# A gated delta rule: the triangular inverse's blocks moved in narrow transfers, its turns on VectorE, and v's convolution taps on GpSimd

## The chip, the cores and the metric

The kernel runs on one core of a Trainium2 chip. The metric is the device time of one execution in microseconds (us).

## The reference

A layer of four parts on x of shape (4, 256, 256): softmax attention, a mixture of experts, a gated delta rule with 32 heads, and the same mixture again. The change is in the delta rule:

```python
q, k, v = conv over time (4 taps, per channel) of the projections of x
q, k = l2norm(q) * DK ** -0.5, l2norm(k)
def step(S, q_t, k_t, v_t, g_t, b_t):
    S = S * exp(g_t)
    delta = (v_t - k_t @ S) * b_t
    S = S + outer(k_t, delta)
    return S, q_t @ S
o = o * rsqrt(mean(o * o) + EPS) * norm_weight * sigmoid(z)
return o @ w_out.T
```

## The kernel before

The delta rule goes over 16 pairs of heads, in chunks of 128 tokens; the recurrence within a chunk becomes a solve with a unit triangular matrix, whose 64x64 diagonal blocks are inverted. For each pair, the 64x64 blocks of all four batches and of both chunks and heads (NG = 4 groups q) go out to DRAM, their 16x16 diagonal blocks come back as `small_L`, VectorE inverts these row by row, and the result goes through DRAM into `TB`. Two joins (16 to 32, 32 to 64) then make the 64x64 inverses `TT` on TensorE; each turns the inverse first (`turn`, a multiplication by the unit matrix, copied from PSUM by ScalarE to `TN`), multiplies (`join`, masked by VectorE) and subtracts (`delta`). While pair p is solved (`recur`), the products of pair p+1 and the projections and convolutions of pair p+2 are made; in `invert` of pair p+1 its own inversion alternates with pair p+2's turns to tokens. Each engine has its own program, and all order comes from semaphores.

Of the kernel before, what the change touches and what calls it, by code (L numbers as in the profile page):

```python
# [13 lines left out]
P = 128  # L14
# [961 lines left out]
PER = D // BLK  # L976
SMALL_STEPS = 2 * (BLK - 1) + 1
NG = 4
# [3 lines left out]
def stage_delta(k, I_):  # L982
# [11 lines left out]
    with semaphores(nc) as take, ExitStack() as ctx:  # L994
# [176 lines left out]
        conv_v = sb("conv_v", [P, B, T])  # L1171
        w_gated = sb("w_gated", [P, H])
# [22 lines left out]
        joined = sb("joined", [P, NG, B, D])  # L1195
        rows_of = sb("rows_of", [P, NG, B, D])
# [19 lines left out]
        conv_step = [sem(f"conv_step{j}") for j in range(3)]  # L1216
# [18 lines left out]
        image_zero = sem("image_zero")  # L1235
        image_L_out = sem("image_L_out")
# [5 lines left out]
        TN_in_psum = sem("TN_in_psum")  # L1242
# [36 lines left out]
        C = [PS[:, 4 + q, 0:B * D].rearrange("p (b t) -> p b t", b=B) for q in range(NG)]  # L1279

        image_L, image_T = k.images
# [4 lines left out]
        with nc.Block() as block:  # L1286

            @block.sync
            def _(sp):
# [3 lines left out]
                def send_blocks(n, par):  # L1293

                    if n > 0:
                        sp.wait_ge(small_L_loaded, n * PER * 16)
                    sp.wait_ge(both_done, (n + 1) * 2 * NG)
                    for h, half in enumerate(HALVES):
                        sp.dma_start(image_L[h].rearrange("x j i -> j x i"),
                                     LT[half, par, :, :, half].rearrange("p q b t -> p (q b) t"))\  # L1300
                            .then_inc(image_L_out, 16)
                    sp.wait_ge(image_L_out, (n + 1) * 2 * 16)
                    if n > 0:
                        sp.wait_ge(small_done, n * SMALL_STEPS)
                    for blk in range(PER):
                        rows, part = slice(blk * BLK, (blk + 1) * BLK), slice(32 * blk, 32 * (blk + 1))
                        sp.dma_start(small_L[part, :, :], image_L[:, :, rows, rows].rearrange("h x j i -> (h x) j i"))\
                            .then_inc(small_L_loaded, 16)

                def fetch_blocks(n):  # L1310

                    sp.wait_ge(small_done, (n + 1) * SMALL_STEPS)
                    if n > 0:
                        sp.wait_ge(TB_loaded, n * 2 * 16)
                    for blk in range(PER):
                        rows, part = slice(blk * BLK, (blk + 1) * BLK), slice(32 * blk, 32 * (blk + 1))
                        sp.dma_start(image_T[:, :, rows, rows].rearrange("h x j i -> (h x) j i"), small_T[part, :, :])\
                            .then_inc(small_T_out, 16)
                    sp.wait_ge(small_T_out, (n + 1) * PER * 16)
                    if n > 0:  # L1320
                        sp.wait_ge(TT_done, ((n - 1) * NL + 1) * NG)
                    for h, half in enumerate(HALVES):
                        sp.dma_start(TB[half, :, :, :].rearrange("p q b t -> p (q b) t"),
                                     image_T[h].rearrange("x j i -> j x i")).then_inc(TB_loaded, 16)

                sp.dma_start(image_T.rearrange("h x j i -> (h x j i)").rearrange("(p n) -> p n", p=P),
                             I_["zeros"][:, 0:2 * NG * B * D * D // P]).then_inc(image_zero, 16)
# [4 lines left out]
                sp.wait_ge(image_zero, 16)  # L1332
# [13 lines left out]
            def _(pe):  # L1346
                def project(p, par, m):

                    j, half = m // 2, m % 2
# [28 lines left out]
                def to_tokens(p, par, m):  # L1378

                    j, half = m // 2, m % 2  # L1380
                    pe.wait_ge(conv_step[j], (p + 1) * TAPS)
# [40 lines left out]
                def turn(p, lv, q):  # L1422

                    if lv == 0:
                        pe.wait_ge(TB_loaded, (p + 1) * 2 * 16)
                        if p > 0:
                            if q < 2:
                                pe.wait_ge(o_first_done, (p - 1) * 2 + q + 1)
                            else:
                                pe.wait_ge(o_tok_done, (p - 1) * 2 + q - 1)  # L1430
                    else:
                        pe.wait_ge(TT_done, (p * NL + lv - 1) * NG + q + 1)
                    inv = TB if lv == 0 else TT
                    for b in range(B):
                        for half in HALVES:
                            last = pe.matmul(C[q][half, b, :], inv[half, q, b, :], ident2[half, :],  # L1436
                                             start=True, stop=True)
                    last.then_inc(TN_in_psum, 1)

                def join(p, par, lv, q):  # L1440

                    pe.wait_ge(TN_done, (p * NL + lv) * NG + q + 1)
                    for b in range(B):
                        for half in HALVES:
                            last = pe.matmul(C[q][half, b, :], LT[half, par, q, b, half], TN[half, q, b, :],  # L1445
                                             start=True, stop=True)
                    last.then_inc(join_in_psum, 1)

                def delta(p, lv, q):

                    pe.wait_ge(joined_done, (p * NL + lv) * NG + q + 1)
                    inv = TB if lv == 0 else TT
                    for b in range(B):
                        for half in HALVES:
                            last = pe.matmul(C[q][half, b, :], joined[half, q, b, :], inv[half, q, b, :],  # L1455
                                             start=True, stop=True)
                    last.then_inc(delta_in_psum, 1)

                def invert(n, par, after_n, behind):
                    for q in range(NG):  # L1460
                        turn(n, 0, q)
                    for q in range(NG):
                        join(n, par, 0, q)
                        if after_n:
                            to_tokens(n + 1, 1 - par, q)
# [4 lines left out]
                    for q in range(NG):  # L1470
                        turn(n, 1, q)
# [168 lines left out]
            def _(act):  # L1640
                def copy_projected(p, m):
                    j, half = m // 2, m % 2
                    if m % 2 == 0 and p > 0:
                        act.wait_ge(conv_step[j], p * TAPS)
# [16 lines left out]
                def first_tap(p, par, j):  # L1661
# [5 lines left out]
                    elif p >= 2:  # L1667
                        act.wait_ge(seen_in_psum, (p - 1) * 2)
                    act.wait_ge(pad_done, p * 6 + 2 * j + 2)
                    nc.scalar.activation(conv_of(par, j), pad[:, j, :, TAPS - 1:TAPS - 1 + T], ACT.Copy,  # L1670
                                         scale=w_pair[:, par, w0:w0 + 1]).then_inc(conv_step[j], 1)
# [7 lines left out]
                def copy_turned(n, lv, q):  # L1679
                    act.wait_ge(TN_in_psum, (n * NL + lv) * NG + q + 1)  # L1680
                    nc.scalar.copy(TN[:, q], C[q]).then_inc(TN_done, 1)  # L1681

                def invert(n, after_n, behind):
                    for q in range(NG):
                        copy_turned(n, 0, q)
# [3 lines left out]
                    for q in range(NG):  # L1689
                        copy_turned(n, 1, q)  # L1690
# [11 lines left out]
                def recur(p, par):  # L1702
# [30 lines left out]
                    start_conv(0)  # L1733
                    run_ahead(2, 3)
                    for hd in range(2):
                        copy_u(p, 2 + hd)
                    start_conv(1)
                    run_ahead(4, 5)
                    start_conv(2)
# [17 lines left out]
                for j in range(3):  # L1757
                    copy_projected(0, 2 * j)
                    copy_projected(0, 2 * j + 1)
# [5 lines left out]
                for j in range(3):  # L1765
                    copy_projected(1, 2 * j)
                    copy_projected(1, 2 * j + 1)
# [11 lines left out]
            def _(dve):  # L1779
# [63 lines left out]
                def small_start(n):  # L1843

                    dve.wait_ge(small_L_loaded, (n + 1) * PER * 16)
                    if n > 0:
                        dve.wait_ge(small_T_out, n * PER * 16)
# [12 lines left out]

                def mask_join(n, lv, q):
                    dve.wait_ge(join_in_psum, (n * NL + lv) * NG + q + 1)
                    nc.vector.tensor_tensor(joined[:, q], C[q], bc(off_mask[:, lv, :], 1, B), ALU.mult)\
                        .then_inc(joined_done, 1)

                def take_delta(n, lv, q):
                    dve.wait_ge(delta_in_psum, (n * NL + lv) * NG + q + 1)
                    inv = TB if lv == 0 else TT
                    nc.vector.tensor_tensor(TT[:, q], inv[:, q], C[q], ALU.subtract).then_inc(TT_done, 1)  # L1869

                def invert(n, par, after_n, behind):
                    for q in range(NG):
                        mask_join(n, 0, q)
                        if after_n:
                            if q == 1:
# [3 lines left out]
                    for q in range(NG):  # L1879
                        take_delta(n, 0, q)  # L1880
                    if after_n:
# [23 lines left out]
                def recur(p, par):  # L1905
# [45 lines left out]
                    convolve(2, 1, 2, 3)  # L1951
# [16 lines left out]
                for j in range(3):  # L1968
# [13 lines left out]
                for j in range(3):  # L1982
                    for step in range(1, TAPS):
                        conv_tap(1, 1, j, step)
                invert(0, 0, True, False)
# [9 lines left out]
            def _(pool):  # L1995
# [43 lines left out]

                def norm_out(p, par):  # L2040
# [31 lines left out]
                pool.memset(pad[:, :, :, :], 0.0).then_inc(pads_zero, 1)  # L2072
                for q in range(NG):
                    make_g_tri(0, q)
                lengths(0, 0)
                begin(0)
                lengths(1, 1)
                for p in range(NP):
                    n = p + 1
                    if n < NP:  # L2080
                        begin(n)
                    norm_out(p, p % 2)
# [4 lines left out]
def build(nc, I_, out):  # L2087
# [5 lines left out]
    k.images = [nc.dram_tensor(f"image{i}", [2, NG * B, D, D], F32).ap() for i in range(2)]  # L2093
# [109 lines left out]
```

## Time and profile before

| | |
|---|---|
| time, median of 3 runs | 1606.86 us (1605.01 to 1608.8) |
| profiled execution | 1611.44 us, span 1609.7 us |
| PE, DVE, ACT, POOL busy | 82%, 58%, 32%, 30% |
| first and last start of a turn of TB (L1436) | 451.6 and 1420.2 us |
| DMA, mean over the span | 49 GB/s, 165307 packets, 139509 of them under 512 B |

PE is TensorE's matmuls, PEld its weight loads, DVE VectorE, ACT ScalarE, POOL GpSimd, SP SyncE, SPq the queue of transfers that SP issues. The profiled execution is one run of its own; its span is what the shares refer to. L1436 is line 1436 of the kernel. In a row, an operation reads "out<-in", and the time in brackets is how long its engine had been idle before it, with what ended that.

### The profile page before, as it was taken

How to read it: one execution, taken by the hardware profiler on the slowest of the kernel's cores; microseconds unless marked ns; L12 is line 12 of the kernel's file. 1: busy time of each engine (PE TensorE's matmuls, PEld its weight loads, DVE VectorE, ACT ScalarE, POOL GpSimd, SP SyncE). 2: the span in 40 equal slices, each digit the busy share in tenths (PEclk: the TensorE clock that was granted, in tenths of full speed). 3: DMA queues.
4: the chain of work that ended last, by engine and by line, in shares of the span. 5: the costliest groups of instructions: out<-in, count | busy, mean ns of one | idle time of the engine just before them, and what ended most of it. 6: DMA issues, size and time to landing. Idle time of an engine off the chain costs nothing. (4 is left out here: it accounts for less than half of the span.)

```text
span 1609.7 us, 31643 instructions
## 1 busy us (share of the span) xinstructions
PE 1320.4 (82%) x12724; PEld 953.7 (59%) x12724; DVE 935.3 (58%) x2193; ACT 509.8 (32%) x1137; POOL 481.6 (30%) x413
## 2 busy tenths in 40 slices
PE   2888876965778988989889889898898899885685
PEld 1555554633466666766666667666666676675352
DVE  2878872233567576575675766856757667533222
ACT  0444441214324333243242342433323424222130
POOL 2000003041432433533534335334343353211304
PEclk9899997987889999999999999999999999895797
DMA  5000013631112112021121120211211202112272
GB/s 176 1 1 1 1 42 111 206 92 53 17 31 51 18 35 50 15 38 21 32 50 18 34 49 5 49 19 34 50 18 35 43 10 38 17 22 81 85 218 92
DMA packets 165307, 78.65 MB, mean 49 GB/s; under 512 B 139509, under 2 KB 152844, under 8 KB 165104
## 3 DMA queue, kind: packets, MB, share of 16 engines
q1 hardware_dynamic: 162096, 68.60, 18.7%
q0 software_dynamic: 3072, 8.11, 1.6%
q8 instruction: 99, 1.62, 0.4%
q14 instruction: 40, 0.33, 0.1%
HBM read 57.04 MB, written 24.64 MB: 51 GB/s over the span
## 5 line engine op out<-in xcount | busy, mean ns | idle before, releaser
L1359 PE MATMUL psum<-d_xT,d_w_pair 128*128 128x512 f32 x384 | 184.0, 618 | 7.4 <-DMA d_w_pair<-in_d_w_pair 7.1
L1833 DVE TENSOR_TENSOR d_both<-psum,d_decay_incl 128x512 f32<-128x512 f32 x128 | 82.5, 685 | 96.6 <-PE psum L1418 79.0
L2042 POOL TENSOR_TENSOR d_o_sum_e<-d_o_sum,d_q_floor 128x16 f32<-128x16 f32 x16 | 17.1, 1066 | 401.1 <-DVE d_o_sum L1840 401.1
L1785 DVE SCALAR_TENSOR_TENSOR d_conv_qk<-d_pad,d_w_pair,d_conv_qk 128x1024 f32<-128x1024 f32 x96 | 121.6, 1280 | 19.0 <-ACT d_conv_qk L1670 17.8
L2030 POOL TENSOR_TENSOR d_decay_incl<-d_decay,tri_incl 128x512 f32<-128x512 f32 x64 | 80.3, 1265 | 153.2 <-ACT d_decay L1677 153.2
L1359 PEld LDWEIGHTS psum<-d_xT,d_w_pair 128*128 128x128 f32 x384 | 69.6, 193 | 79.0 <-issue 67.4
L1436 PE MATMUL psum<-d_ident,d_TB 64*64 64x64 f32 x1024 | 48.5, 275 | 70.3 <-DMA d_TB<-image 70.3
L1646 ACT COPY d_pad<-psum 128x512 f32<-128x512 f32 x96 | 56.3, 586 | 155.2 <-PE psum L1359 155.2
L1436 PEld LDWEIGHTS psum<-d_ident,d_TB 64*64 64x64 f32 x1024 | 45.8, 186 | 73.4 <-DMA d_TB<-image 73.4
L336 ACT ACTIVATE a_probs<-psum,a_neg_max 128x256 f32<-128x256 f32 x128 | 59.4, 469 | 75.6 <-DVE a_neg_max L394 74.7
L1681 ACT COPY d_TN<-psum 128x256 f32<-128x256 f32 x128 | 47.6, 372 | 112.5 <-PE psum L1436 106.4
L1445 PE MATMUL psum<-d_TN,d_both 64*64 64x64 f32 x2048 | 80.9, 230 | 0.0
L1677 ACT ACTIVATE d_decay<-psum 128x512 f32<-128x512 f32 x64 | 38.2, 597 | 130.2 <-PE psum L1405 130.2
L1445 PEld LDWEIGHTS psum<-d_TN,d_both 64*64 64x64 f32 x2048 | 71.2, 143 | 11.2 <-issue 8.7
L201 PE MATMUL psum<-a_kT,a_qT 128*128 128x512 f32 x128 | 68.0, 627 | 11.9 <-issue 7.2
L1613 PE MATMUL psum<-d_w_gated,d_oT 128*128 128x256 f32 x256 | 73.9, 415 | 3.2 <-ACT d_oT L1754 3.2
L943 POOL DMA_INDIRECT m_got<-slot_results,m_slot_out x32 | 35.4, 1107 | 127.5 <-SPq L937 118.3
L1869 DVE TENSOR_TENSOR d_TT<-d_TT,psum 128x256 f32<-128x256 f32 x64 | 26.7, 420 | 80.6 <-PE psum L1455 80.6
L1418 PE MATMUL psum<-d_conv_qk 64*128 64x256 f32 x512 | 69.0, 399 | 2.0 <-DVE d_both L1833 2.0
L784 POOL MEMSET m_ones<- 128x128 bf16 x2 | 0.4, 204 | 230.2 <-POOLq L61 230.2
L1510 PEld LDWEIGHTS psum<-d_u,d_both 128*128 128x128 f32 x512 | 64.0, 200 | 8.0 <-issue 6.7
L2037 POOL TENSOR_TENSOR d_decay_incl<-d_decay_incl,d_k_weight 128x512 f32<-128x512 f32 x64 | 65.9, 1040 | 0.0
(211 smaller groups left out, 2954.4 us busy)
## 6 DMA issues: line engine op xcount, KB each, us to landing
m_w_gu<-in_m_w_gu SPq DMA_DIRECT2D x32, 352.0 KB, 5.3
d_w_pair<-in_d_w_pair SPq DMA_DIRECT2D x16, 518.0 KB, 4.8
image<-d_both SPq DMA_DIRECT2D x32, 256.0 KB, 4.2
d_TB<-image SPq DMA_DIRECT2D x32, 256.0 KB, 4.7
m_w_d<-in_m_w_d SPq DMA_DIRECT2D x32, 176.0 KB
m_rows<-slot_rows SPq DMA_DIRECT2D x32, 128.0 KB, 2.7
slot_results<-m_res SPq DMA_DIRECT2D x32, 128.0 KB, 5.3
d_w_out<-in_d_w_out SPq DMA_DIRECT2D x16, 128.0 KB, 4.3
```

The costliest lines, as they stand in the source:

```text
L201: pe.matmul(SC[s % 3], qT[:, par, u, qt * P:(qt + 1) * P], kT[:, par, u, r:r + 2, :], start=True, stop=True).then_inc(scores_done, 1)
L336: nc.scalar.activation(probs[:, s % 3, h, :], SC[s % 3][:, h, :], ACT.Exp, bias=neg_max[:, s % 4, h:h + 1], accum_out=row_sum[:, s % 4, h: ...
L1359: last = pe.matmul(PS[:, m % 4, :], w_pair[:, par, w0:w0 + P], xT[:, c, half * 512:(half + 1) * 512], start=(c == 0), stop=(c == KC - 1))
L1418: last = pe.matmul(PS[:, 2 * pairb + hd, e * 2 * P:(e + 1) * 2 * P], rows[:, 1, :], rows, start=True, stop=True)
L1436: last = pe.matmul(C[q][half, b, :], inv[half, q, b, :], ident2[half, :], start=True, stop=True)
L1445: last = pe.matmul(C[q][half, b, :], LT[half, par, q, b, half], TN[half, q, b, :], start=True, stop=True)
L1510: last = pe.matmul(G[q][:, b, 0:D], AT[:, par, q, b, :], u[:, q, b, :], start=True, stop=True)
L1613: last = pe.matmul(PS[:, m, n % 2 * H:(n % 2 + 1) * H], oT[:, n * P:(n + 1) * P], w_gated[:, :], start=True, stop=True)
L1785: nc.vector.scalar_tensor_tensor(out=conv_of(par, j), in0=pad[:, j, :, tap:tap + T], scalar=w_pair[:, par, w0:w0 + 1], in1=conv_of(par, j) ...
L1833: nc.vector.tensor_tensor(both[:, par, q, 2 * pairb:2 * pairb + 2], prod, bc(decay_incl[:, q, 2 * pairb:2 * pairb + 2, :], 2, 2), ALU.mult)\
L2030: pool.tensor_tensor(decay_incl[:, q], decay[:, q], bc(k.tri_incl[:, :], 1, B), ALU.mult)\
L2037: pool.tensor_tensor(decay_incl[:, q], decay_incl[:, q], bc(k_weight[:, par, hd, ch:NT:2], 2, P), ALU.mult).then_inc(weighed_done, 1)
```

## The change

The 64x64 images in DRAM are replaced by an array of 16x16 blocks: eight transfers of 16 rows each take the diagonal blocks out and one loads `small_L`; one takes `small_T` out and eight write `TB`, whose other places GpSimd sets to zero once. `turn` on TensorE and its copy on ScalarE are gone: VectorE's transpose, which turns each 32x32 block where it stands, makes `TN` from `TB`, and `TN_left` from the left half of `TT`. The second join multiplies, masks and subtracts half of the columns. Projections come in the order v, q, k; v's taps 1 to 3 are multiplied and added by GpSimd. Two of the four turns of q's and k's tokens, q's, stand in front of the first join.

```diff
+ORDER = (2, 0, 1)
 # SyncE
 def send_blocks(n, par):
-    for h, half in enumerate(HALVES):
-        sp.dma_start(image_L[h].rearrange("x j i -> j x i"),
-                     LT[half, par, :, :, half].rearrange("p q b t -> p (q b) t"))...
+    for blk in range(NBLK):
+        rows = slice(blk * BLK, (blk + 1) * BLK)
+        sp.dma_start(blocks_L[blk].rearrange("x j i -> j x i"),
+                     LT[rows, par, :, :, rows].rearrange("p q b t -> p (q b) t"))...
...
-    for blk in range(PER):
-        sp.dma_start(small_L[part, :, :], image_L[:, :, rows, rows].rearrange("h x j i -> (h x) j i"))...
+    sp.dma_start(small_L[:, :, :], blocks_L.rearrange("k x j i -> (k x) j i"))...
 def fetch_blocks(n):
...
-    for blk in range(PER):
-        sp.dma_start(image_T[:, :, rows, rows].rearrange("h x j i -> (h x) j i"), small_T[part, :, :])...
+    sp.dma_start(blocks_T.rearrange("k x j i -> (k x) j i"), small_T[:, :, :])...
...
-    for h, half in enumerate(HALVES):
-        sp.dma_start(TB[half, :, :, :].rearrange("p q b t -> p (q b) t"),
-                     image_T[h].rearrange("x j i -> j x i"))...
+    for blk in range(NBLK):
+        rows = slice(blk * BLK, (blk + 1) * BLK)
+        c0 = blk * BLK % D
+        sp.dma_start(TB[rows, :, :, c0:c0 + BLK].rearrange("p q b t -> p (q b) t"),
+                     blocks_T[blk].rearrange("x j i -> j x i"))...
 # TensorE
 def invert(n, par, after_n, behind):
-    for q in range(NG):
-        turn(n, 0, q)
+    if after_n:
+        to_tokens(n + 1, 1 - par, 0)
+        to_tokens(n + 1, 1 - par, 1)
     for q in range(NG):
         join(n, par, 0, q)
-        if after_n:
-            to_tokens(n + 1, 1 - par, q)
+        if after_n and q % 2:
+            to_tokens(n + 1, 1 - par, 2 + q // 2)
     for q in range(NG):
         delta(n, 0, q)
     if after_n:
         to_tokens(n + 1, 1 - par, 4)
-    for q in range(NG):
-        turn(n, 1, q)
...
 # VectorE
+def turn_base(n, q):
+    if q == 0:
+        dve.wait_ge(TB_loaded, (n + 1) * NBLK * 16)
+    nc.vector.transpose(TN[:, q].rearrange("p b t -> p (b t)"),
+                        TB[:, q].rearrange("p b t -> p (b t)")).then_inc(TN_done, 1)
+def turn_left(n, q):
+    dve.wait_ge(TT_done, n * NL * NG + q + 1)
+    nc.vector.transpose(TN_left[:, q], TT[:, q, :, LEFT]).then_inc(TN_done, 1)
...
 def invert(n, par, after_n, behind):
+    for q in range(NG):
+        turn_base(n, q)
...
     for q in range(NG):
         take_delta(n, 0, q)
+        if q > 0:
+            turn_left(n, q - 1)
+    turn_left(n, NG - 1)
...
     convolve(1, 2, 3)
-    convolve(2, 1, 2, 3)
 # ScalarE, in recur
-    start_conv(0)
+    start_conv(2)
     run_ahead(2, 3)
     for hd in range(2):
         copy_u(p, 2 + hd)
+    start_conv(0)
+    run_ahead(4, 5)
     start_conv(1)
-    run_ahead(4, 5)
-    start_conv(2)
 # GpSimd
+def convolve_v(p, par):
+    for step in range(1, TAPS):
...
+        pool.tensor_scalar(v_part[:, :, :], pad[:, 2, :, tap:tap + T], w_pair[:, par, w0:w0 + 1],
+                           None, ALU.mult).then_inc(v_part_done, 1)
+        pool.wait_ge(v_part_done, p * (TAPS - 1) + step)
+        pool.tensor_tensor(conv_v[:, :, :], conv_v[:, :, :], v_part[:, :, :], ALU.add).then_inc(v_added, 1)
...
+convolve_v(0, 0)
 for q in range(NG):
     make_g_tri(0, q)
 lengths(0, 0)
 begin(0)
+convolve_v(1, 1)
 lengths(1, 1)
 for p in range(NP):
     n = p + 1
     if n < NP:
         begin(n)
+    if n + 1 < NP:
+        convolve_v(n + 1, (n + 1) % 2)
     norm_out(p, p % 2)
```

## Rows read from the trace of the kernel before

**Rows 1.** PE's waits, 480 to 1180 us: us in total, times, longest

```profile
PE psum L1436 <- DMA d_TB<-image: 43.1, 11, 4.7
```

**Rows 2.** Timeline, 800 to 870 us: start us, busy us, engine, line, operation

```profile
826.52 1.90 SPq L1317 DMA_DIRECT2D image<-d_small_T  x4
...
829.85 1.32 SPq L1323 DMA_DIRECT2D d_TB<-image  x2
...
835.31 3.68 PE L1436 MATMUL psum<-d_ident,d_TB 64*64 64x64 f32 x64 [4.25 <-DMA d_TB<-image]
...
836.32 3.92 DVE L1785 SCALAR_TENSOR_TENSOR d_conv_v<-d_pad,d_w_pair,d_conv_v 128x1024 f32<-128x1024 f32 x3
...
846.61 2.08 PE L1436 MATMUL psum<-d_ident,d_TT 64*64 64x64 f32 x64
```

**Rows 3.** Groups by line, 480 to 1180 us: busy us, mean ns, idle before

```profile
L1863 DVE TENSOR_TENSOR d_joined<-psum,d_off_mask 128x256 f32<-128x256 f32 x88 | 34.2, 416 | 11.2 <-PE psum L1445 11.0
...
L2049 POOL TENSOR_TENSOR d_o_out<-d_o_tok,d_o_rnorm 128x1024 f32<-128x1024 f32 x11 | 30.3, 2751 | 0.9
```

More of the change, by code:

```diff
@@ L975 @@
 BLK = 16
-PER = D // BLK
+NBLK = P // BLK
+ORDER = (2, 0, 1)
 SMALL_STEPS = 2 * (BLK - 1) + 1
@@ L1171, in stage_delta @@
         conv_v = sb("conv_v", [P, B, T])
+        v_part = sb("v_part", [P, B, T])
         w_gated = sb("w_gated", [P, H])
@@ L1195, in stage_delta @@
         joined = sb("joined", [P, NG, B, D])
+        TN_left = sb("TN_left", [P, NG, B, D // 2])
+        joined_left = sb("joined_left", [P, NG, B, D])
         rows_of = sb("rows_of", [P, NG, B, D])
@@ L1215, in stage_delta @@
         w_gated_done = sem("w_gated_done")
-        conv_step = [sem(f"conv_step{j}") for j in range(3)]
+        conv_step = [sem(f"conv_step{j}") for j in range(2)]
+        v_started = sem("v_started")
+        v_part_done = sem("v_part_done")
+        v_added = sem("v_added")
         tok_in_psum = sem("tok_in_psum")
@@ L1234, in stage_delta @@
         both_done = sem("both_done")
-        image_zero = sem("image_zero")
-        image_L_out = sem("image_L_out")
+        blocks_zero = sem("blocks_zero")
+        blocks_out = sem("blocks_out")
         small_L_loaded = sem("small_L_loaded")
@@ L1241, in stage_delta @@
         TT_done = sem("TT_done")
-        TN_in_psum = sem("TN_in_psum")
+        right_zero = sem("right_zero")
         TN_done = sem("TN_done")
@@ L1279, in stage_delta @@
         C = [PS[:, 4 + q, 0:B * D].rearrange("p (b t) -> p b t", b=B) for q in range(NG)]
-        image_L, image_T = k.images
+        C_half = [PS[:, 4 + q, 0:B * D // 2].rearrange("p (b t) -> p b t", b=B) for q in range(NG)]
+        LEFT, RIGHT = slice(0, D // 2), slice(D // 2, D)
+        blocks_L, blocks_T = k.blocks
         def conv_of(par, j):
@@ L1295, in send_blocks @@
                     if n > 0:
-                        sp.wait_ge(small_L_loaded, n * PER * 16)
+                        sp.wait_ge(small_L_loaded, n * 16)
                     sp.wait_ge(both_done, (n + 1) * 2 * NG)
-                    for h, half in enumerate(HALVES):
-                        sp.dma_start(image_L[h].rearrange("x j i -> j x i"),
-                                     LT[half, par, :, :, half].rearrange("p q b t -> p (q b) t"))\
-                            .then_inc(image_L_out, 16)
-                    sp.wait_ge(image_L_out, (n + 1) * 2 * 16)
+                    for blk in range(NBLK):
+                        rows = slice(blk * BLK, (blk + 1) * BLK)
+                        sp.dma_start(blocks_L[blk].rearrange("x j i -> j x i"),
+                                     LT[rows, par, :, :, rows].rearrange("p q b t -> p (q b) t"))\
+                            .then_inc(blocks_out, 16)
+                    sp.wait_ge(blocks_out, (n + 1) * NBLK * 16)
                     if n > 0:
                         sp.wait_ge(small_done, n * SMALL_STEPS)
-                    for blk in range(PER):
-                        rows, part = slice(blk * BLK, (blk + 1) * BLK), slice(32 * blk, 32 * (blk + 1))
-                        sp.dma_start(small_L[part, :, :], image_L[:, :, rows, rows].rearrange("h x j i -> (h x) j i"))\
-                            .then_inc(small_L_loaded, 16)
+                    sp.dma_start(small_L[:, :, :], blocks_L.rearrange("k x j i -> (k x) j i"))\
+                        .then_inc(small_L_loaded, 16)
                 def fetch_blocks(n):
@@ L1313, in fetch_blocks @@
                     if n > 0:
-                        sp.wait_ge(TB_loaded, n * 2 * 16)
-                    for blk in range(PER):
[L1316 to L1319, printed above, removed]
+                        sp.wait_ge(TB_loaded, n * NBLK * 16)
+                    sp.dma_start(blocks_T.rearrange("k x j i -> (k x) j i"), small_T[:, :, :])\
+                        .then_inc(small_T_out, 16)
+                    sp.wait_ge(small_T_out, (n + 1) * 16)
                     if n > 0:
                         sp.wait_ge(TT_done, ((n - 1) * NL + 1) * NG)
-                    for h, half in enumerate(HALVES):
-                        sp.dma_start(TB[half, :, :, :].rearrange("p q b t -> p (q b) t"),
-                                     image_T[h].rearrange("x j i -> j x i")).then_inc(TB_loaded, 16)
-                sp.dma_start(image_T.rearrange("h x j i -> (h x j i)").rearrange("(p n) -> p n", p=P),
-                             I_["zeros"][:, 0:2 * NG * B * D * D // P]).then_inc(image_zero, 16)
+                    for blk in range(NBLK):
+                        rows = slice(blk * BLK, (blk + 1) * BLK)
+                        c0 = blk * BLK % D
+                        sp.dma_start(TB[rows, :, :, c0:c0 + BLK].rearrange("p q b t -> p (q b) t"),
+                                     blocks_T[blk].rearrange("x j i -> j x i")).then_inc(TB_loaded, 16)
                 load_pair(0, 0)
@@ L1331, in _ @@
                 send_blocks(0, 0)
-                sp.wait_ge(image_zero, 16)
+                sp.wait_ge(blocks_zero, 1)
                 fetch_blocks(0)
@@ L1347, in project @@
                 def project(p, par, m):
-                    j, half = m // 2, m % 2
+                    j, half = ORDER[m // 2], m % 2
                     if m == 0:
@@ L1380, in to_tokens @@
                     j, half = m // 2, m % 2
-                    pe.wait_ge(conv_step[j], (p + 1) * TAPS)
+                    if j == 2:
+                        pe.wait_ge(v_added, (p + 1) * (TAPS - 1))
+                    else:
+                        pe.wait_ge(conv_step[j], (p + 1) * TAPS)
                     if m < 2:
@@ L1420, in products_of, with join @@
                     last.then_inc(kk_in_psum, 1)
[L1422 to L1433, printed above, removed]
+                def join(p, par, lv, q):
+                    if lv == 0 and p > 0:
+                        if q < 2:
+                            pe.wait_ge(o_first_done, (p - 1) * 2 + q + 1)
+                        else:
+                            pe.wait_ge(o_tok_done, (p - 1) * 2 + q - 1)
+                    pe.wait_ge(TN_done, (p * NL + lv) * NG + q + 1)
+                    out, turned = (C, TN) if lv == 0 else (C_half, TN_left)
                     for b in range(B):
                         for half in HALVES:
[L1436 to L1445, printed above, removed]
+                            last = pe.matmul(out[q][half, b, :], LT[half, par, q, b, half], turned[half, q, b, :],
                                              start=True, stop=True)
@@ L1451, in delta @@
                     pe.wait_ge(joined_done, (p * NL + lv) * NG + q + 1)
-                    inv = TB if lv == 0 else TT
                     for b in range(B):
                         for half in HALVES:
-                            last = pe.matmul(C[q][half, b, :], joined[half, q, b, :], inv[half, q, b, :],
-                                             start=True, stop=True)
+                            if lv == 0:
+                                last = pe.matmul(C[q][half, b, :], joined[half, q, b, :], TB[half, q, b, :],
+                                                 start=True, stop=True)
+                            else:
+                                last = pe.matmul(C_half[q][half, b, :], joined_left[half, q, b, :],
+                                                 TT[half, q, b, RIGHT], start=True, stop=True)
                     last.then_inc(delta_in_psum, 1)
                 def invert(n, par, after_n, behind):
-                    for q in range(NG):
-                        turn(n, 0, q)
+                    if after_n:
+                        to_tokens(n + 1, 1 - par, 0)
+                        to_tokens(n + 1, 1 - par, 1)
                     for q in range(NG):
                         join(n, par, 0, q)
-                        if after_n:
-                            to_tokens(n + 1, 1 - par, q)
+                        if after_n and q % 2:
+                            to_tokens(n + 1, 1 - par, 2 + q // 2)
                     for q in range(NG):
@@ L1641, in copy_projected @@
                 def copy_projected(p, m):
-                    j, half = m // 2, m % 2
+                    j, half = ORDER[m // 2], m % 2
                     if m % 2 == 0 and p > 0:
-                        act.wait_ge(conv_step[j], p * TAPS)
+                        if j == 2:
+                            act.wait_ge(v_added, p * (TAPS - 1))
+                        else:
+                            act.wait_ge(conv_step[j], p * TAPS)
                     act.wait_ge(proj_done, p * 6 + m + 1)
@@ L1668, in first_tap @@
                         act.wait_ge(seen_in_psum, (p - 1) * 2)
-                    act.wait_ge(pad_done, p * 6 + 2 * j + 2)
+                    act.wait_ge(pad_done, p * 6 + 2 * ORDER.index(j) + 2)
                     nc.scalar.activation(conv_of(par, j), pad[:, j, :, TAPS - 1:TAPS - 1 + T], ACT.Copy,
-                                         scale=w_pair[:, par, w0:w0 + 1]).then_inc(conv_step[j], 1)
+                                         scale=w_pair[:, par, w0:w0 + 1]).then_inc(v_started if j == 2 else conv_step[j], 1)
                 def exp_decay(p, q):
@@ L1677, in exp_decay @@
                     nc.scalar.activation(decay[:, q], four(q), ACT.Exp).then_inc(decay_done, 1)
-                def copy_turned(n, lv, q):
-                    act.wait_ge(TN_in_psum, (n * NL + lv) * NG + q + 1)
-                    nc.scalar.copy(TN[:, q], C[q]).then_inc(TN_done, 1)
                 def invert(n, after_n, behind):
-                    for q in range(NG):
-                        copy_turned(n, 0, q)
                     if after_n:
@@ L1688, in invert @@
                             square_of(n + 1, m)
-                    for q in range(NG):
-                        copy_turned(n, 1, q)
                     if behind:
@@ L1756, in _ @@
                 act.wait_ge(pads_zero, 1)
-                for j in range(3):
-                    copy_projected(0, 2 * j)
-                    copy_projected(0, 2 * j + 1)
+                for i, j in enumerate(ORDER):
+                    copy_projected(0, 2 * i)
+                    copy_projected(0, 2 * i + 1)
                     first_tap(0, 0, j)
@@ L1764, in _ @@
                     exp_decay(0, q)
-                for j in range(3):
-                    copy_projected(1, 2 * j)
-                    copy_projected(1, 2 * j + 1)
+                for i, j in enumerate(ORDER):
+                    copy_projected(1, 2 * i)
+                    copy_projected(1, 2 * i + 1)
                     first_tap(1, 1, j)
@@ L1843, in small_start @@
                 def small_start(n):
-                    dve.wait_ge(small_L_loaded, (n + 1) * PER * 16)
+                    dve.wait_ge(small_L_loaded, (n + 1) * 16)
                     if n > 0:
-                        dve.wait_ge(small_T_out, n * PER * 16)
+                        dve.wait_ge(small_T_out, n * 16)
                     nc.vector.tensor_copy(small_T[:, :, :], small_eye[:, :, :]).then_inc(small_done, 1)
@@ L1859, in small_rows @@
                                                 ALU.subtract).then_inc(small_done, 1)
+                def turn_base(n, q):
[6 more added lines that the diff above has]
+                    nc.vector.transpose(TN_left[:, q], TT[:, q, :, LEFT]).then_inc(TN_done, 1)
                 def mask_join(n, lv, q):
                     dve.wait_ge(join_in_psum, (n * NL + lv) * NG + q + 1)
-                    nc.vector.tensor_tensor(joined[:, q], C[q], bc(off_mask[:, lv, :], 1, B), ALU.mult)\
-                        .then_inc(joined_done, 1)
+                    if lv == 0:
+                        nc.vector.tensor_tensor(joined[:, q], C[q], bc(off_mask[:, 0, :], 1, B), ALU.mult)\
+                            .then_inc(joined_done, 1)
+                    else:
+                        nc.vector.tensor_tensor(joined_left[:, q, :, LEFT], C_half[q],
+                                                bc(off_mask[:, 1, LEFT], 1, B), ALU.mult).then_inc(joined_done, 1)
                 def take_delta(n, lv, q):
                     dve.wait_ge(delta_in_psum, (n * NL + lv) * NG + q + 1)
-                    inv = TB if lv == 0 else TT
-                    nc.vector.tensor_tensor(TT[:, q], inv[:, q], C[q], ALU.subtract).then_inc(TT_done, 1)
+                    if lv == 0:
+                        nc.vector.tensor_tensor(TT[:, q], TB[:, q], C[q], ALU.subtract).then_inc(TT_done, 1)
+                    else:
+                        nc.vector.tensor_tensor(TT[:, q, :, RIGHT], TT[:, q, :, RIGHT], C_half[q], ALU.subtract)\
+                            .then_inc(TT_done, 1)
                 def invert(n, par, after_n, behind):
+                    for q in range(NG):
+                        turn_base(n, q)
                     for q in range(NG):
@@ L1874, in invert @@
                         if after_n:
-                            if q == 1:
+                            if q == 2:
                                 lengths(n + 1, 0)
@@ L1966, in add_out @@
                         .then_inc(x_done, 1)
-                for j in range(3):
+                for j in range(2):
                     for step in range(1, TAPS):
@@ L1981, in _ @@
                 small_rows(0, BLK - 1, 0)
-                for j in range(3):
+                for j in range(2):
                     for step in range(1, TAPS):
                         conv_tap(1, 1, j, step)
+                dve.wait_ge(right_zero, 1)
                 invert(0, 0, True, False)
@@ L2038, in weigh_decay @@
                                        ALU.mult).then_inc(weighed_done, 1)
+                def convolve_v(p, par):
+                    for step in range(1, TAPS):
+                        tap = TAPS - 1 - step
+                        w0 = KC * 4 * P + 2 * TAPS + tap
+                        if step == 1:
+                            pool.wait_ge(v_started, p + 1)
+                        if p > 0 or step > 1:
+                            pool.wait_ge(v_added, p * (TAPS - 1) + step - 1)
+                        pool.tensor_scalar(v_part[:, :, :], pad[:, 2, :, tap:tap + T], w_pair[:, par, w0:w0 + 1],
+                                           None, ALU.mult).then_inc(v_part_done, 1)
+                        pool.wait_ge(v_part_done, p * (TAPS - 1) + step)
+                        pool.tensor_tensor(conv_v[:, :, :], conv_v[:, :, :], v_part[:, :, :], ALU.add)\
+                            .then_inc(v_added, 1)
                 def norm_out(p, par):
@@ L2072, in _ @@
                 pool.memset(pad[:, :, :, :], 0.0).then_inc(pads_zero, 1)
+                pool.memset(joined_left[:, :, :, :], 0.0).then_inc(right_zero, 1)
+                pool.memset(TB[:, :, :, :], 0.0).then_inc(blocks_zero, 1)
+                convolve_v(0, 0)
                 for q in range(NG):
@@ L2092, in build @@
     results = [nc.dram_tensor(f"slot_results{run}", [E * CAP, H], F32).ap() for run in range(2)]
-    k.images = [nc.dram_tensor(f"image{i}", [2, NG * B, D, D], F32).ap() for i in range(2)]
+    k.blocks = [nc.dram_tensor(f"small_blocks{i}", [NBLK, NG * B, BLK, BLK], F32).ap() for i in range(2)]
     with ExitStack() as ctx:
```

## The prediction

> Where the change acts, TensorE sets the pace: a pair takes (1420.2 - 451.6) / 15 = 64.6 us, and TensorE stands still in it for little more than the wait for TB, 43.1 us in 11 pairs, 3.9 us each [rows 1].
>
> In the pair shown, TensorE turned TB from 835.31 us on for 3.68 us, and the second join's input from 846.61 us for 2.08 us [rows 2]. The change takes both off TensorE, 5.8 us a pair, and the copies through PSUM with them. It puts VectorE's transposes in their place, by my estimate about as long as VectorE's other operations on 128x256, 0.42 us each [rows 3], four and then four of half the size: 2.5 us. VectorE loses v's taps, 3.92 us, and is free for the transposes at about 836.3 us [rows 2]. So the first join can begin at about 836.8 us instead of after the 3.68 us of turns, near 839; two of q's token turns fill some of the wait ahead of it. The rest of the inversion is then a chain of VectorE and TensorE by turns, so not all of the 5.8 us comes back: I count 2 us at the first join and 1.5 to 2 us at the second, 3.7 us a pair.
>
> The transfers come out about even: the four that carry small_T out become one, so that TB's can start earlier than 3.3 us after them, but TB's two become eight, and two took 1.32 us to issue [rows 2].
>
> GpSimd takes six operations on 128x1024 a pair; at 2.75 us each [rows 3] that is 16.5 us, in a stretch where GpSimd mostly waits. In the first pair they stand ahead of other work: about +5 us.
>
> Sum: 15 x 3.7 - 5 = 50 us less.
>
> The strongest way to slower: eight issues at 0.66 us, twice on the way to TB, land TB 5 us later, past the first join of before, which with a slow start on GpSimd gives 1618 us.
>
> I predict 1556 us, 8 times in 10 between 1520 and 1592; faster 0.87, within 0.2% 0.04, slower 0.09.

## The result and the profile after

The changed kernel takes 1775.88 us (median of 4 runs, 1769.78 to 1778.5) against 1606.51 us: a ratio of 1.1047, 95% interval 1.1016 to 1.1079. Slower by 169.4 us, where 50 us less were forecast. The profiled execution took 1776.73 us, its span is 1774.9 us.

The page of the changed kernel: busy us and share by engine, then the granted clock of TensorE in 40 slices (tenths), then the two groups that are new on GpSimd.

```profile
PE 1366.1 (77%) x10676; PEld 977.5 (55%) x10676; DVE 1016.7 (57%) x2273; ACT 464.0 (26%) x1009; POOL 730.2 (41%) x511
...
PEclk9899978968788786978878697887968888687797
...
L2064 POOL TENSOR_SCALAR d_v_part<-d_pad,d_w_pair 128x1024 f32<-128x1024 f32 x48 | 139.3, 2902 | 122.0 <-ACT d_conv_v L1672 118.8
...
L2067 POOL TENSOR_TENSOR d_conv_v<-d_conv_v,d_v_part 128x1024 f32<-128x1024 f32 x48 | 118.8, 2476 | 4.0
```

TensorE has 2,048 matmuls fewer and is busy for longer, 1366.1 us against 1320.4 us; its mean granted clock went from 0.917 to 0.821. VectorE lost 48 operations of 1.28 us and gained 128 transposes of 0.3 to 0.4 us, and its busy time rose, 935.3 to 1016.7 us. Two things slowed down that the change doesn't name.

TensorE's waits in the changed kernel, 480 to 1300 us (us in total, times, longest):

```profile
PE psum L1401 <- DVE d_conv_qk L1779: 76.3, 11, 7.8
PE psum L1442 <- DVE d_TN L1858: 36.5, 11, 3.3
PE psum L1595 <- DVE d_v_tok L1814: 35.5, 20, 3.2
```

The kernel before had the wait for TB, 3.9 us a pair [rows 1], and a small one ahead of the output's turn, where TensorE transposes the finished pair's output (480 to 1180 us):

```profile
PE psum L1596 <- DVE d_v_tok L1820: 13.8, 22, 1.6
```

Now there are three: about 6.9 us for q's taps, 3.3 us for the transposes, and, ahead of the output's turn (L1595), up to 3.2 us for VectorE's rescaling of v, which frees the place in PSUM that the output goes to.

One pair in stretches (length in us, then busy time by engine, and after POOL's count the granted clock): the inversion from its first join to the output's turn, and from there to the next solve. Before:

```profile
838.78:852.14 13.36, 12.51 (x284) 10.93 (x283) 11.31 (x26) 4.25 (x9) 7.97 (x8) 0.96 0.01 3
852.14:864.34 12.20, 11.59 (x97) 7.13 (x97) 4.86 (x10) 2.96 (x5) 1.80 (x2) 1.00 0.00 1
```

After:

```profile
911.73:925.55 13.82, 10.68 (x208) 9.63 (x209) 10.90 (x31) 1.19 (x2) 8.70 (x8) 0.75 0.01 2
925.55:943.78 18.23, 18.07 (x96) 11.79 (x96) 4.28 (x10) 2.96 (x5) 2.10 (x3) 0.58 0.00 1
```

The last stretch holds nearly the same work (97 and 96 matmuls), and takes 18.23 us instead of 12.20 us, at a granted clock of 0.58 instead of 1.00: mostly at the lower of the two levels, 1.2 instead of 2.4 GHz. Ahead of these stretches, from the first read of `seen` to the first join, it is 32.0 us (879.69 to 911.73) instead of 27.4 us (811.43 to 838.78). Together: 4.7 + 0.5 + 6.0 = 11.2 us in this pair. Over all pairs, from the first read of `seen` to the last (486.4 to 1445.5 us before, 494.5 to 1612.7 us after), it is 159 us, 10.6 us a pair; the first pair's read comes 8.1 us later.

Between the first join's subtraction and the output's turn, where TensorE's second turn was, the stretch got no shorter. Before and after:

```profile
844.01:852.14 8.13, 7.28 (x201) 6.70 (x201) 7.64 (x19) 2.08 (x5) 4.62 (x5) 1.00 0.01 2
```

```profile
917.32:925.55 8.23, 5.09 (x137) 4.77 (x137) 7.75 (x23) 0.82 (x2) 4.32 (x5) 0.89 0.01 2
```

TensorE's work fell from 7.28 to 5.09 us, but VectorE is busy for nearly all of the stretch, 7.64 and 7.75 us, and sets its length; TensorE spends what it gained standing still.

Where the clock falls in this pair: the last products ahead of the wait for v's rescaling, that wait, the products behind it, and the run of 128x512 products (L1414) at the end.

```profile
917.32:922.41 5.09, 5.09 (x137) 4.74 (x136) 4.78 (x13) 0.82 (x2) 1.18 (x4) 1.00 0.01 3
922.41:925.55 3.14, 0.00 (x0) 0.03 (x1) 2.97 (x11) 0.00 (x0) 3.14 (x2) 0.72 0.00 0
925.55:939.67 14.12, 13.96 (x88) 10.16 (x89) 3.35 (x9) 1.17 (x2) 0.31 (x1) 0.50 0.00 1
939.67:943.78 4.11, 4.11 (x9) 1.63 (x7) 0.94 (x2) 1.79 (x3) 1.79 (x2) 0.86 0.00 0
```

TensorE had the full clock again after the two earlier waits, stood for 3.14 us, and came out at 0.50. It stayed there for 14.12 us, in 13.96 of which it was busy. The groups of 520 to 1300 us say the same of the other pairs (busy us, mean ns): behind the wait a product of the output takes 674 ns, while those just ahead of the wait take 221 and 220 ns.

```profile
L1612 PE MATMUL psum<-d_w_gated,d_oT 128*128 128x256 f32 x160 | 83.0, 674 | 0.0
...
L1452 PE MATMUL psum<-d_TB,d_joined 64*64 64x64 f32 x664 | 21.8, 221 | 0.0
...
L1442 PE MATMUL psum<-d_TN_left,d_both 64*64 64x32 f32 x640 | 20.6, 220 | 0.0
```

In the kernel before (480 to 1180 us) both kinds are at their short times:

```profile
L1613 PE MATMUL psum<-d_w_gated,d_oT 128*128 128x256 f32 x165 | 46.5, 404 | 1.7 <-ACT d_oT L1754 1.7
...
L1455 PE MATMUL psum<-d_TB,d_joined 64*64 64x64 f32 x704 | 23.0, 220 | 0.0
```

### The profile page after: what moved, and what is told of

Read it like the earlier page. It is cut to its first block and busy times, and to the rows that moved or that the text cites. A ratio compares the mean times of both kernels' runs of the same rounds, so it can differ in the third digit from the quotient of the medians.

```text
span 1774.9 us, 27708 instructions
## 1 busy us (share of the span) xinstructions
PE 1366.1 (77%) x10676; PEld 977.5 (55%) x10676; DVE 1016.7 (57%) x2273; ACT 464.0 (26%) x1009; POOL 730.2 (41%) x511
## 5 line engine op out<-in xcount | busy, mean ns | idle before, releaser
L2064 POOL TENSOR_SCALAR d_v_part<-d_pad,d_w_pair 128x1024 f32<-128x1024 f32 x48 | 139.3, 2902 | 122.0 <-ACT d_conv_v L1672 118.8
L1779 DVE SCALAR_TENSOR_TENSOR d_conv_qk<-d_pad,d_w_pair,d_conv_qk 128x1024 f32<-128x1024 f32 x96 | 149.2, 1568 | 19.2 <-ACT d_conv_qk L1672 17.9
L1401 PE MATMUL psum<-ident,d_conv_qk 128*128 128x128 f32 x256 | 61.3, 402 | 120.0 <-DVE d_conv_qk L1779 120.0
L1852 DVE TENSOR_TENSOR d_small_T<-d_small_T,d_small_step 128x15 f32<-128x15 f32 (+7 forms) x240 | 124.1, 517 | 8.2
L1612 PE MATMUL psum<-d_w_gated,d_oT 128*128 128x256 f32 x256 | 126.1, 648 | 1.0 <-ACT d_oT L1748 1.0
L2067 POOL TENSOR_TENSOR d_conv_v<-d_conv_v,d_v_part 128x1024 f32<-128x1024 f32 x48 | 118.8, 2476 | 4.0
L1401 PEld LDWEIGHTS psum<-ident,d_conv_qk 128*128 128x128 f32 x256 | 44.6, 206 | 127.2 <-DVE d_conv_qk L1779 124.1
L1660 ACT ACTIVATE d_square<-psum 128x512 f32<-128x512 f32 x64 | 38.2, 597 | 166.7 <-DVE d_ssum L1785 111.6
L1612 PEld LDWEIGHTS psum<-d_w_gated,d_oT 128*128 128x128 f32 x256 | 72.7, 312 | 16.3 <-issue 1.5
L1414 PE MATMUL psum<-d_g_tri,d_after 128*128 128x512 f32 x128 | 75.8, 747 | 5.2 <-DVE d_v_tok L1814 5.2
```

Source lines behind the costliest of these rows:

```text
L1401: last = pe.transpose(PS[:, m % 4, n * P:(n + 1) * P], flat[:, t0:t0 + P], ident[:, :])
L1414: pe.matmul(PS[:, q, :], after[:, :], g_tri[:, q, :, :].rearrange("p b t -> p (b t)"), start=True, stop=True).then_inc(decay_in_psum, 1)
L1612: last = pe.matmul(PS[:, m, n % 2 * H:(n % 2 + 1) * H], oT[:, n * P:(n + 1) * P], w_gated[:, :], start=True, stop=True)
L1779: nc.vector.scalar_tensor_tensor(out=conv_of(par, j), in0=pad[:, j, :, tap:tap + T], scalar=w_pair[:, par, w0:w0 + 1], in1=conv_of(par, j) ...
L1852: nc.vector.tensor_tensor(small_T[:, 0:m, m:BLK], small_T[:, 0:m, m:BLK], row, ALU.subtract).then_inc(small_done, 1)
L2064: pool.tensor_scalar(v_part[:, :, :], pad[:, 2, :, tap:tap + T], w_pair[:, par, w0:w0 + 1], None, ALU.mult).then_inc(v_part_done, 1)
```

## What held VectorE

Timeline of the changed kernel, in the same pair (start us, busy us, engine, line, operation):

```profile
888.38 0.21 DVE L1852 TENSOR_TENSOR d_small_T<-d_small_T,d_small_step 128x48 f32<-128x48 f32 x1
888.62 0.22 DVE L1849 TENSOR_TENSOR d_small_step<-d_small_L,d_small_T 128x55 f32<-128x55 f32 x1
888.85 2.35 POOL L2067 TENSOR_TENSOR d_conv_v<-d_conv_v,d_v_part 128x1024 f32<-128x1024 f32 x1
888.87 2.40 DVE L1852 TENSOR_TENSOR d_small_T<-d_small_T,d_small_step 128x55 f32<-128x55 f32 x1
...
896.71 2.88 POOL L2064 TENSOR_SCALAR d_v_part<-d_pad,d_w_pair 128x1024 f32<-128x1024 f32 x1
896.73 0.23 DVE L1849 TENSOR_TENSOR d_small_step<-d_small_L,d_small_T 128x55 f32<-128x55 f32 x1
896.99 0.93 DVE L1852 TENSOR_TENSOR d_small_T<-d_small_T,d_small_step 128x55 f32<-128x55 f32 x1
...
897.96 0.21 DVE L1849 TENSOR_TENSOR d_small_step<-d_small_L,d_small_T 128x48 f32<-128x48 f32 x1
...
899.66 4.75 DVE L1779 SCALAR_TENSOR_TENSOR d_conv_qk<-d_pad,d_w_pair,d_conv_qk 128x1024 f32<-128x1024 f32 x2
899.67 2.34 POOL L2067 TENSOR_TENSOR d_conv_v<-d_conv_v,d_v_part 128x1024 f32<-128x1024 f32 x1
...
950.88 4.05 POOL L2018 TENSOR_TENSOR d_g_tri<-tri_incl,d_g 128x512 f32<-128x512 f32 x4
951.19 2.48 DVE L1827 TENSOR_TENSOR d_both<-psum,d_decay_incl 128x512 f32<-128x512 f32 x4 [0.65 <-PE psum L1427]
```

An operation of the row-by-row inverse that takes 0.22 us takes 2.40 us, and ends when GpSimd's addition ends; two of q's taps take 4.75 us instead of 2.6 us. All of these have two operands in SBUF. Products that read one operand from PSUM (`d_both`) pass beside GpSimd's operations: four in 2.48 us, no slower than the 0.69 us that `d_seen`, of the same size and also from PSUM, takes at 879.69 us with GpSimd idle. The Trainium skill ("SBUF — State Buffer", section "Summary: rules for kernel authors") says that of a VectorE instruction with two SBUF inputs and a GpSimd instruction that reads SBUF, the one issued second is blocked until the first has finished. The additions agree (2.40 us). The multiplications agree only in part: during one of 2.88 us one VectorE operation is held to 0.93 us, and others pass at their own 0.21 us.

## The experiments

Theory 1 was that GpSimd's taps are the cause and TensorE's waits and clock follow from them; theory 2, that TensorE, without its turns, has waits of its own, and loses its clock there whoever makes the taps.

**1. v's taps back on VectorE, the rest of the change kept.**

```diff
-    if n + 1 < NP:
-        convolve_v(n + 1, (n + 1) % 2)      # GpSimd
...
     convolve(1, 2, 3)                        # VectorE
+    convolve(2, 1, 2, 3)
```

> The changed kernel with v's taps 1 to 3 back on VectorE, behind k's taps; all else of the change stays. Theory 1 (GpSimd's taps hold up VectorE's operations with two operands in SBUF, 7.9 us a pair by the two traces, and TensorE's longer standstill and lower clock only follow from that): nearly all of the loss goes, 1570 to 1625 us, and the row-by-row inverse takes its 8.3 us of before again. Theory 2 (with its turns gone TensorE stands still ahead of the first join and ahead of v's rescaling whoever makes the taps, and its clock is at the lower level for the 18 us after): the last stretch of a pair stays near 18 us instead of 12.2, 1680 to 1720 us.

Measured: 1727.37 us, ratio 1.0745 (1.0682 to 1.0809), 48.5 us below the changed kernel. VectorE's operations take their own time again. Groups of VectorE, 480 to 1300 us (busy us, mean ns), of the changed kernel:

```profile
L1779 DVE SCALAR_TENSOR_TENSOR d_conv_qk<-d_pad,d_w_pair,d_conv_qk 128x1024 f32<-128x1024 f32 x66 | 102.0, 1559 | 0.8
L1852 DVE TENSOR_TENSOR d_small_T<-d_small_T,d_small_step 128x15 f32<-128x15 f32 (+4 forms) x165 | 90.5, 549 | 5.7
L1849 DVE TENSOR_TENSOR d_small_step<-d_small_L,d_small_T 128x15 f32<-128x15 f32 (+4 forms) x165 | 48.8, 296 | 5.6
```

and of this one:

```profile
L1785 DVE SCALAR_TENSOR_TENSOR d_conv_qk<-d_pad,d_w_pair,d_conv_qk 128x1024 f32<-128x1024 f32 x66 | 83.5, 1279 | 0.8
...
L1858 DVE TENSOR_TENSOR d_small_T<-d_small_T,d_small_step 128x15 f32<-128x15 f32 (+4 forms) x165 | 34.1, 206 | 5.7
L1855 DVE TENSOR_TENSOR d_small_step<-d_small_L,d_small_T 128x15 f32<-128x15 f32 (+4 forms) x165 | 34.0, 206 | 5.6
```

So the hold was 15 x (0.343 + 0.090) + 6 x 0.28 = 8.2 us a pair. Yet most of the loss stays. In this kernel, TensorE's waits from 480 to 1300 us, and in the fence behind them the last stretch of a pair (columns as above):

```profile
PE psum L1442 <- DVE d_TN L1864: 96.9, 11, 8.8
PE psum L1595 <- DVE d_v_tok L1820: 38.8, 22, 3.2
```

```profile
896.48:915.76 19.28, 18.83 (x96) 11.79 (x97) 4.28 (x10) 2.96 (x5) 2.51 (x3) 0.56 0.00 1
```

Theory 1 falls as the whole cause: with VectorE free of GpSimd, TensorE still waits 8.8 and 3.2 us, and the last stretch takes 19.28 us at a clock of 0.56. The time lies just above theory 2's range.

**2. The kernel before, with v's taps on GpSimd and the order v, q, k alone.**

```diff
+ORDER = (2, 0, 1)
...
+    if n + 1 < NP:
+        convolve_v(n + 1, (n + 1) % 2)      # GpSimd
...
-    convolve(2, 1, 2, 3)                     # VectorE
```

> The kernel before with one part of the change alone: the order v, q, k and v's taps on GpSimd; TensorE's turns, ScalarE's copies and the transfers of 64x64 images stay as before. Theory 1 (the taps hold up VectorE): the row-by-row inverse grows from 8.3 to about 15 us, TB lands 6 us later, TensorE waits about 10 us instead of 4.25, and the kernel takes 1700 to 1760 us. Theory 2 (the loss comes from TensorE's missing turns): 1600 to 1630 us.

Measured: 1736.3 us, ratio 1.0805 (1.0726 to 1.0885), mean clock 0.895. Its wait for TB, 480 to 1300 us, and behind it its last stretch:

```profile
PE psum L1444 <- DMA d_TB<-image: 131.0, 11, 12.2
```

```profile
835.45:847.65 12.20, 11.59 (x97) 7.13 (x97) 4.86 (x10) 2.96 (x5) 1.79 (x2) 1.00 0.00 0
```

The time lies in theory 1's range and far above theory 2's. The wait for TB is 11.9 us a pair instead of 3.9 us, 8.0 us x 15 = 120 of the 130 us. The hold by GpSimd is a loss in itself. But the last stretch is what it was before, 12.20 us at full clock, though a wait of some 12 us lies ahead of the inversion: here the turns are still TensorE's, and ahead of the output's turn it stands for 0.86 us. The slow last stretch belongs to the other part of the change.

**3 and 4. TensorE kept at work in its waits, first attempt.** Matmuls with results that nobody reads, ahead of q's tokens, of the first join and of the output's turn; 3 is the changed kernel with them, 4 is the kernel of experiment 1 with them. Each filling first waits until its place in PSUM is free; those lines are left out here.

```diff
+def fill(bank, count):
+    for _ in range(count):
+        pe.matmul(PS[:, bank, :], ident[:, :], xT[:, 0, 0:512], start=True, stop=True)
...
+    fill(0, 15)     # 4: none
     to_tokens(n + 1, 1 - par, 0)
     to_tokens(n + 1, 1 - par, 1)
+    fill(2, 7)      # 4: 14
...
+    fill(2, 4)
     turn_out(n - 1, 0)
```

> The changed kernel with matmuls of 128x512 that nobody reads put into TensorE's three waits of a pair: 15 ahead of q's token turns, 7 ahead of the first join, 4 ahead of the turn of the output. They shorten no wait; they only keep TensorE at work. If the lower clock costs what the two traces suggest, 6.0 us in the last stretch of a pair and about 1 us in the inversion: 1665 to 1705 us, with the clock of the last stretch near 1.00 instead of 0.58. If VectorE alone sets the pace and the slow matmuls run beside it: 1765 to 1790 us.

> The changed kernel with v's taps back on VectorE, and with matmuls that nobody reads in TensorE's waits: 14 ahead of the first join, 4 ahead of the turn of the output. Theory 2 (TensorE's standstill and clock are a loss of their own): 80 to 110 us below the kernel with v's taps on VectorE alone, 1575 to 1610 us. Theory 1 (they only follow from GpSimd's taps): within 20 us of that kernel.

Measured: 1807.29 us (1.1247, 1.1166 to 1.1328) and 1708.08 us (1.0611, 1.0545 to 1.0677); the first lies outside both ranges; the second is 19 us below the kernel of experiment 1, just inside theory 1's 20 us and far from theory 2's range. But neither speaks on the theories, as the filling was too long. The timeline of 3 shows it:

```profile
905.76 13.04 PE L1461 MATMUL psum<-d_xT,ident 128*128 128x512 f32 x30
```

The 15 are 30 instructions of 0.43 us, twice what was counted, and outlast the wait of 7 us by 6 us. In 4 the 14 take 12.2 us in a wait of 8.8 us. The last stretches, though, already ran at a clock of 1.00, in 11.51 us (3) and 11.52 us (4).

**5 and 6. The same in counts that fit.** 5 is the changed kernel, 6 that with v's taps on VectorE.

```diff
+    fill(0, 7)      # 6: none
     to_tokens(n + 1, 1 - par, 0)
     to_tokens(n + 1, 1 - par, 1)
+    fill(2, 4)      # 6: 10
...
+    fill(4, 2)      # ahead of the second join
     for q in range(NG):
         join(n, par, 1, q)
+    fill(2, 2)
     turn_out(n - 1, 0)
```

> The changed kernel with matmuls that nobody reads, now in counts that fit the waits, since each of 128x512 is two instructions of 0.43 us at the full clock: 7 ahead of q's token turns, 4 ahead of the first join, 2 ahead of the second join (whose mask VectorE reaches later anyway), 2 ahead of the turn of the output. If the lower clock is a loss of its own beside VectorE's delay: the last stretch of a pair 12 us instead of 18.2 and the waits no longer, 1660 to 1700 us. If the matmuls only fill time that VectorE's delay sets: 1765 to 1790 us.

> The same with v's taps back on VectorE: 10 such matmuls ahead of the first join, 2 ahead of the second, 2 ahead of the turn of the output. If what is left of the loss with the taps back (1727 against 1607 us) is the clock after TensorE's standstill: 1610 to 1645 us, the last stretch of a pair 12 us instead of 18.4. If it is the transposes and transfers themselves: over 1690 us.

Measured: 1657.65 us (1.0337, 1.0289 to 1.0386) and 1617.69 us (1.0066, 1.0036 to 1.0097): 118 and 110 us below the same kernels without the filling; the first is 2 us under its range of a clock that is a loss of its own, the second within its range. The last stretch of 5, and from its page the clock in 40 slices:

```profile
807.86:819.87 12.01, 11.45 (x97) 7.10 (x95) 4.24 (x9) 2.96 (x5) 1.81 (x3) 1.00 0.00 1
```

```profile
PEclk9899988976899999999999999999999999986798
```

and of 6:

```profile
791.47:803.49 12.02, 11.45 (x97) 7.11 (x95) 4.24 (x9) 2.96 (x5) 1.82 (x3) 1.00 0.01 2
```

Work that does nothing for the result makes the kernel 118 us faster: the stretch of 18.23 us takes 12.01 us, at a clock of 1.00.

## Why the prediction was wrong

The forecast was 1556 us, between 1520 and 1592; the kernel took 1775.88 us.

| median us | v's taps on GpSimd | v's taps on VectorE |
|---|---|---|
| the change's other parts, TensorE's waits left empty | 1775.88 | 1727.37 |
| the same, TensorE's waits filled with unused matmuls | 1657.65 | 1617.69 |

**The main cause is TensorE's clock, 118 of the 169 us.** The step that failed: the forecast priced TensorE's turns as 5.8 us of work a pair taken away, with all its other work at the speed of before. The second of these turns, 2.08 us, had stood between the first join and the output's turn, where TensorE transposes the finished pair's output. In that stretch VectorE sets the pace, busy for 7.64 of 8.13 us before and 7.75 of 8.23 us after. So TensorE, without its turn, reached the output's turn early and stood there for 3.14 us instead of 0.85 us, until VectorE had rescaled v. (The forecast counted little more than the wait for TB; the kernel before waited here too, 13.8 us in 11 pairs.) The granted clock was 1.00 ahead of this standstill and 0.50 for 14.12 us behind it. The stretch from the output's turn to the next solve, with the same work, took 18.23 us instead of 12.20 us, at a clock of 0.58 instead of 1.00.

It was shown by filling TensorE's waits with matmuls that nobody reads: the same stretch took 12.01 us at a clock of 1.00, the inversion ahead of it 11.89 us instead of 13.82 us, and the kernel 1657.65 instead of 1775.88 us. With v's taps on VectorE the filling gave 110 us. The waits were filled together, so the price of each alone was not measured. That the last stretch is slow because of the later wait is read from the traces: after the earlier waits the clock was full again, 1.00 over the 5.09 us ahead of the later one, and in the kernel before with only v's taps moved, which waits 12 us ahead of the inversion but less than 1 us ahead of the output's turn, the last stretch keeps 12.20 us at full clock. The Trainium skill ("TensorE: Matmul & The Clock Gate", section "What's actually happening") calls the throttled clock the default state, from which activity releases it; the mean granted clock of 0.942 with the waits filled, against 0.821 without, agrees, but the 14.12 us at 0.50, with TensorE busy in 13.96 of them, agree only in part. Why these products didn't bring the clock back stays open.

**Second, GpSimd's taps were not free: 40 to 48.5 us.** The forecast put them where GpSimd mostly waits, and never asked what VectorE does there: its row-by-row inverse, on the only path to TB. GpSimd's operations held VectorE's by 8.2 us a pair. Taking v's taps from VectorE gave back 3.92 us ahead of the transposes, and a wait of VectorE for ScalarE's squares of the output, 1.6 us a pair with the taps on VectorE, fell away; so about 2.7 us a pair were lost. The first join came 32.0 us after the read of `seen` (a product of the solve, with which a pair's cycle begins here), against 29.3 us with v's taps back on VectorE and 27.4 us in the kernel before: 4.7 us later instead of 2 us earlier. With the taps back on VectorE the kernel took 1727.37 us, and with the waits filled as well 1617.69 us instead of 1657.65 us. The parts don't add up: the taps on GpSimd alone, in the kernel before, cost 130 us (1736.3 us), the rest of the change alone 121 us, both 169 us. In the kernel before TB's landing sets TensorE's wait, so that the whole hold shows there: the wait grew by 8.0 us a pair.

**Third, the gain came back in neither half.** At the second join 1.5 to 2 us a pair were forecast. From the first join's subtraction to the output's turn TensorE's work fell from 7.28 to 5.09 us, but the stretch took 8.23 us instead of 8.13 us, as VectorE sets the pace there. At the first join 2 us were forecast, and they came in neither place of v's taps. On GpSimd the taps held VectorE. On VectorE they stood ahead of the transposes, which began only when the taps had ended (28.7 us after the read of `seen`), and the first join followed 2 us later than before. What did get shorter is the part from the first join to its subtraction, 3.33 us with the clock held instead of 5.23 us at a clock of 0.89: two of the four turns of q's and k's tokens now stand ahead of it. That about makes up for the later start: with the taps on VectorE and the clock held, the kernel takes 1617.69 us against 1608.41 us of before on that chip, a ratio of 1.0066 (1.0036 to 1.0097). What the change would give with v's taps off VectorE and no hold was not run.

Right in size: the transposes, 1.42 us for four where 0.42 us each was the estimate; GpSimd's own time, 3 x (2.87 + 2.36) = 15.7 us, where 16.5 us was. But the latter came from a row that hid the very cause: GpSimd's product that makes `o_out` took 2.75 us in the kernel before, while VectorE made v's taps, and 1.90 us after, when it didn't. The first pair, priced at about +5 us, came 8.1 us later, and with v's taps back on VectorE 2.4 us earlier than before. The transfers, called even, got somewhat faster: from the first send of the blocks to the start of the row-by-row inverse it took 8.4 us before and 7.4 us after (medians of the 16 pairs), with eight sends instead of two. On the way back TB's eight sends took 3.76 us, and the transposes began without a wait for TB. So the rival that was named, more issues that land TB 5 us later, was not the one that came true.

## What to carry to other kernels

Before giving an idle engine work, look at what its neighbour does in that stretch: here work on an idle GpSimd held VectorE by 8.2 us a pair, where both read SBUF, while VectorE's products that read one operand from PSUM passed in their own time (four in 2.48 us). And taking work off an engine that sets the pace can slow down what is left on it, as here 12.20 us of work became 18.23 us: the question is not only which microseconds go, but what the engine does in their place, and at which clock the stretch behind it then runs. A fill of unused matmuls that fits the waits is a cheap test for that.

## What the hardware showed that was not expected

- A standstill of 3.14 us took TensorE from a granted clock of 1.00 to 0.50, and there it stayed for 14.12 us although it was busy in 13.96 of them; it rose in the run of 128x512 products that followed. The same matmuls ran at 1.00 throughout when the waits ahead of them were filled.
- Between VectorE and GpSimd it matters which operation it is: an addition of two SBUF operands held VectorE for all of its 2.35 us, a multiplication by one value per partition, 2.88 us long, held one operation to 0.93 us and let the next pass at 0.21 us.
- A matmul of 128x512 in f32 is two instructions of 0.43 us at the full clock (30 for 15 in the timeline): what is counted in calls is half of what runs.
